# Four graph layers on one core: an early tile for the second aggregation, table rows scaled by ScalarE in three quarters, segments of 32 keys

### What is the reference?

```python
def _lap_mul(A, x):
    d = 1.0 / jnp.sqrt(jnp.sum(A, axis=-1))
    return d[:, None] * (A @ (d[:, None] * x))
z = leaky_relu(_lap_mul(A, x) @ W1 + b1, 0.1)      # first aggregation
sq = jnp.sum(z * z, axis=-1)
d2 = jnp.maximum(sq[:, None] + sq[None, :] - 2.0 * (z @ z.T), 0.0)
S = jnp.exp(-jnp.sqrt(d2 + 1e-10) / 2.0)
S = jnp.where(ranks < 4, S, 0.0)                   # the four nearest nodes of each row
out = _lap_mul(S + A, x) @ W2 + b2                 # second aggregation
```

### What does the change do?

Segments have 32 keys where they had 64. The first tile of the second aggregation is loaded into another buffer (`adj_rows`, which later takes the gathered rows) before the search's key rows are stored, and slot 0 takes the second chunk's first tile at once. In quarters 0 to 2 ScalarE scales the table rows and writes the high f16 part, and VectorE writes the low part later; quarter 3 is as it was.

```diff
@@ -34,7 +34,7 @@
 ATT_SCALE = 1.0 / float(C) ** 0.5
 GRP = 1024
 KROWS = 4
-SEG = 64
+SEG = 32
 NSEG = N // SEG
 LAG = 2
 BPQ = NB // TQ
@@ -284,6 +284,7 @@
                 for t in (adj_rows[:, :], R2[:, 0:N], R2[:, N:2 * N])]
         held = [t.bitcast(f16).rearrange("p (a c n) -> p a c n", a=2, c=TC)
                 for t in (R2[:, 0:N], adj_rows[:, :], work[:, :])]
+        early = held[1]
         part_y = maskb[:, :, :].rearrange("p s n -> p (s n)").bitcast(f32)
         kst = R2[:, :].bitcast(f16).rearrange("p (h n) -> p h n", h=HEADS)
         key_rows = [tiles[:, i, :] for i in range(KROWS)]
@@ -345,6 +346,10 @@
         x_ready = [sem(f"x_ready{k}") for k in range(6)]
         tile_in = [sem(f"tile_in{q}") for q in range(TQ)]
         tile_used = [sem(f"tile_used{q}") for q in range(TQ)]
+        early_in = sem("early_in")
+        early_used = sem("early_used")
+        deg2_inverse = sem("deg2_inverse")
+        high_ready = sem("high_ready")
         kept_in = [sem(f"kept_in{q}") for q in range(RES)]
         y_ready = sem("y_ready")
         y_copied = sem("y_copied")
@@ -432,7 +437,7 @@
 
         def later_loads(k, q):
 
-            n = NCH * (k - K_AGG2)
+            n = NCH * (k - K_AGG2) - (1 if q == 0 and k > K_AGG2 else 0)
             return n if k <= K_HOP1 or q >= RES else n - (k - K_HOP1)
 
         def parts_before(j, p):
@@ -442,6 +447,9 @@
 
         def is_kept(k, q):
             return k >= K_HOP1 and q < RES
+
+        def is_early(k, q):
+            return k == K_AGG2 and q == 0
 
         N_CONSTS = 0
         consts = []
@@ -513,7 +521,7 @@
                 if k == K_AGG2 and isinstance(j, int) and j == 0:
                     sp.wait_ge(y_ready, NCH)
                 elif q < RES:
-                    sp.wait_ge(tile_used[q], j + (first_uses[q] + later_loads(k, q) - (1 if is_kept(k, q) else 0)))
+                    sp.wait_ge(tile_used[q], j + (first_uses[q] + later_loads(k, q) - (1 if is_kept(k, q) or is_early(k, q) else 0)))
                 elif k == K_AGG2:
                     sp.wait_ge(tile_used[q], j + first_uses[q])
                 else:
@@ -540,6 +548,10 @@
                 load_first(2 + i)
             for u in range(TQ, len(first_tiles)):
                 load_first(u)
+            sp.wait_ge(sq_split, NCH)
+            sp.wait_ge(zT_ready, NCH)
+            sp.dma_start(early.rearrange("p a c n -> p (a c n)"), adjT[0:P, :]).then_inc(early_in, 16)
+
             def store_key_row(b):
                 s = b % KROWS
                 sp.wait_ge(keys_copied, (b + 1) * NG)
@@ -555,9 +567,16 @@
                     sp.wait_ge(rows_listed, NB - KROWS + q + 1)
                 else:
                     sp.wait_ge(near_found, NB)
-                load_tile(0, q)
+                load_tile(1 if is_early(K_AGG2, q) else 0, q)
             sp.wait_ge(table_out, 16 * TQ)
-            load_rest(K_AGG2)
+            for q in range(1, TQ):
+                slot_free(K_AGG2, 1, q)
+                load_tile(1, q)
+            with sp.Fori(2, NCH) as j:
+                for q in range(TQ):
+                    slot_free(K_AGG2, j, q)
+                    apart(sp)
+                    load_tile(j, q)
 
 
             def load_mask_rows(b):
@@ -697,6 +716,7 @@
 
 
             pool.wait_ge(table_out, 16 * TQ)
+            pool.wait_ge(early_used, 1)
 
             def gather(b):
                 s = b % BPC
@@ -813,12 +833,15 @@
                     if head and is_kept(k, q):
                         pe.wait_ge(kept_in[q], 16)
                         tile = kept[q]
+                    elif head and is_early(k, q):
+                        pe.wait_ge(early_in, 16)
+                        tile = early
                     elif k == K_AGG1:
                         u = first_tiles.index((j, q))
                         pe.wait_ge(tile_in[u % TQ], 16 * (u // TQ + 1))
                         tile = tiles16[:, u % TQ]
                     else:
-                        n = first_loads[q] + later_loads(k, q) + (0 if is_kept(k, q) else 1)
+                        n = first_loads[q] + later_loads(k, q) + (0 if is_kept(k, q) or is_early(k, q) else 1)
                         pe.wait_ge(tile_in[q], j * 16 + 16 * n)
                         tile = tiles16[:, q]
                     for c in range(TC):
@@ -829,6 +852,8 @@
                         ins.then_inc(y_ready, 1)
                     elif k == K_AGG1:
                         ins.then_inc(tile_used[u % TQ], 1)
+                    elif head and is_early(k, q):
+                        ins.then_inc(early_used, 1)
                     elif not (head and is_kept(k, q)):
                         ins.then_inc(tile_used[q], 1)
 
@@ -1264,6 +1289,17 @@
                 act.dma_start(gtab[part, :].rearrange("(b p) f -> p b f", p=P), by_block(scaled_x[:, part]))\
                     .then_inc(table_out, 16)
 
+            def scale_part(j):
+                act.wait_ge(deg2_inverse, j // CPQ + 1)
+                for b in range(j * BPC, (j + 1) * BPC):
+                    own = slice(b * F, (b + 1) * F)
+                    ins = act.activation(scaled_x[:, own], xres[:, own], ACT.Copy, scale=rdeg2[:, b:b + 1])
+                ins.then_inc(x_scaled, 1)
+                act.wait_ge(x_scaled, j + 1)
+                part = slice(j * CH, (j + 1) * CH)
+                act.activation(operand_of[K_AGG2][0][:, part], scaled_x[:, part], ACT.Copy, scale=SPLIT)\
+                    .then_inc(high_ready, 1)
+
             act.wait_ge(y_ready, NCH)
             act.wait_ge(y_copied, NCH)
             for b in range(NB):
@@ -1273,8 +1309,12 @@
                         weights_near(q)
                     if b == BPQ * q + 14:
                         root_near(q)
-                    if b == BPQ * q + 17:
+                    if b in (BPQ * q + 16, BPQ * q + 17):
+                        scale_part(q * CPQ + b - BPQ * q - 16)
+                    if b == BPQ * q + 18:
                         store_table(q)
+            scale_part((TQ - 2) * CPQ)
+            scale_part((TQ - 2) * CPQ + 1)
             store_table(TQ - 2)
             weights_near(TQ - 1)
             root_near(TQ - 1)
@@ -1468,7 +1508,7 @@
                 if part == 0:
                     dve.wait_ge(mask_rows_in[b % BPC], 16 * (b // BPC + 1))
                     if b == 0:
-                        dve.wait_ge(tile_used[0], first_uses[0] + NCH)
+                        dve.wait_ge(tile_used[0], first_uses[0] + NCH - 1)
                     if b >= 2 * BPC:
                         dve.wait_ge(s_ready, (b // BPC - 1) * NB * 4)
                 o, w = part * N // PARTS, N // PARTS
@@ -1645,6 +1685,9 @@
             def scale_near(q):
                 part = slice(q * BPQ, (q + 1) * BPQ)
                 dve.wait_ge(deg2_root, q + 1)
+                if q < TQ - 1:
+                    dve.reciprocal(rdeg2[:, part], deg[:, part]).then_inc(deg2_inverse, 1)
+                    return
                 link(dve.reciprocal(rdeg2[:, part], deg[:, part]))
                 for j in range(q * CPQ, (q + 1) * CPQ):
                     dve.tensor_tensor(by_block(scaled_x[:, j * CH:(j + 1) * CH]), by_block(xres[:, j * CH:(j + 1) * CH]),
@@ -1652,6 +1695,13 @@
                 dve.wait_ge(x_scaled, (q + 1) * CPQ)
                 for j in range(q * CPQ, (q + 1) * CPQ):
                     split(K_AGG2, j, scaled_x[:, j * CH:(j + 1) * CH])
+
+            def keep_low(q):
+                for j in range(q * CPQ, (q + 1) * CPQ):
+                    hi, lo = (part[:, j * CH:(j + 1) * CH] for part in operand_of[K_AGG2])
+                    dve.wait_ge(high_ready, j + 1)
+                    dve.scalar_tensor_tensor(lo, scaled_x[:, j * CH:(j + 1) * CH], SPLIT, hi,
+                                             ALU.mult, ALU.subtract).then_inc(x_ready[K_AGG2], 1)
 
             link(dve.memset(seg_neg[:, :, :], -1.0e9))
             for b in range(NB):
@@ -1665,6 +1715,9 @@
                         sum_near_weights(q)
                     if b == BPQ * q + 13:
                         scale_near(q)
+                    if b == BPQ * q + 16:
+                        keep_low(q)
+            keep_low(TQ - 2)
             for b in range(NB - LAG, NB):
                 search(b)
             place_near(TQ - 1)
```

### Where does the old version spend its time?

The page is one execution under the profiler, slowest core; times in us unless marked ns, Lnnn a source line. Parts: engine busy times, 40 slices in busy tenths (PEclk is TensorE's granted clock), DMA queues, the critical chain, the costliest instruction groups (busy, mean ns, idle before and its releaser), DMA issues.

```text
span 2851.9 us, 42511 instructions
## 1 busy us (share of the span) xinstructions
PE 2620.0 (92%) x15713; PEld 1323.4 (46%) x15713; DVE 1796.2 (63%) x4007; ACT 1119.3 (39%) x1708; POOL 1015.2 (36%) x1343
## 2 busy tenths in 40 slices
PE   4678888998599889999999999999999999999998
PEld 4455544333244435545454545455544444444444
DVE  7898835799545797696969696979414225521122
ACT  3344411575100446656565656565671001100000
POOL 3000000455577006667666766676770000000000
PEclk7789999999899889999999999999999999999999
DMA  9999993688899412111111111212107979899796
GB/s 341 363 403 355 364 402 117 278 351 318 332 404 404 169 56 89 71 60 71 60 71 60 71 63 69 85 46 93 60 5 312 387 305 382 322 360 388 299 407 283
DMA packets 76937, 647.27 MB, mean 227 GB/s; under 512 B 9777, under 2 KB 17969, under 8 KB 43361
## 3 DMA queue, kind: packets, MB, share of 16 engines
q1 hardware_dynamic: 54944, 559.96, 49.6%
q10 hardware_dynamic: 12992, 71.31, 6.6%
q0 software_dynamic: 8832, 13.81, 1.6%
HBM read 501.38 MB, written 143.65 MB: 226 GB/s over the span
## 4 chain that ended last, share of the span: by engine, by line
PE 67%; DVE 18%; DMA 6%; POOL 5%; issue 3%; ACT 2%; DVEq 0%; ACTq 0%; POOLq 0%; SPq 0%
PE PS L752 9%; PE PS L753 9%; PE PS L754 9%; PE PS L1077 8%; PE PS L984 8%; PE PS L1055 7%; PE PS L1059 6%; DVE work L1594 5%; PE PS L1091 4%; POOL adj_rows L706 3%; DMA adjT_tiles<-tiles 3%; PE PS L745 2%; DVE rs_part L1397 2%; DVE near L1694 2%; POOL maskb L724 1%
## 5 line engine op out<-in xcount | busy, mean ns | idle before, releaser
L1694 DVE CUSTOM_DVE_ANT_0 near<-PS,tiles 128x512 bf16<-128x512 f32 x683 | 454.4, 686 | 60.7 <-PE PS L984 59.5
L724 POOL TENSOR_TENSOR work<-work 128x256 f32<-128x256 f32 x512 | 374.3, 768 | 309.8 <-ACT work L1331 159.2
L724 POOL TENSOR_TENSOR maskb<-maskb 128x256 f32<-128x256 f32 x504 | 369.6, 771 | 162.5 <-PE PS L1077 145.4
L1331 ACT ACTIVATE maskb<-PS,zero 128x512 f32<-128x512 f32 x512 | 331.8, 688 | 197.5 <-PE PS L1059 195.4
L984 PE MATMUL PS<-R,qst 128*128 128x512 f16 x1024 | 387.2, 384 | 20.9 <-DVE rs_part L1694 10.6
L1331 ACT ACTIVATE work<-PS,zero 128x512 f32<-128x512 f32 x512 | 330.5, 688 | 192.9 <-PE PS L1059 192.7
L1055 PE MATMUL PS<-qst,R 128*128 128x256 f16 x2048 | 393.5, 274 | 4.1 <-ACT work L1331 2.8
L752 PE MATMUL PS<-tiles,XA 128*128 128x512 f16 x928 | 357.6, 385 | 41.3 <-DMA tiles<-adjT_tiles 33.0
L1059 PE MATMUL PS<-identb,tiles 128*128 128x256 bf16 x2048 | 391.9, 273 | 0.0
L753 PE MATMUL PS<-tiles,XA 128*128 128x512 f16 x928 | 357.3, 385 | 0.0
L754 PE MATMUL PS<-tiles,XA 128*128 128x512 f16 x928 | 356.0, 384 | 0.0
(11 more groups left out here) (263 smaller groups left out, 3667.7 us busy)
## 6 DMA issues: line engine op xcount, KB each, us to landing
tiles<-adjT_tiles SPq DMA_DIRECT2D x162, 2048.0 KB, 9.8
tiles<-in_adj_dram SPq DMA_DIRECT2D x34, 2048.0 KB, 10.6
key_segments<-tiles SPq DMA_DIRECT2D x32, 2048.0 KB, 6.6
adj_rows<-in_adj_dram SPq DMA_DIRECT2D x29, 2048.0 KB, 7.9
adjT_tiles<-tiles ACTq DMA_DIRECT2D x26, 2048.0 KB, 8.2
adjT_tiles<-R ACTq DMA_DIRECT2D x2, 2048.0 KB, 7.5
adjT_tiles<-adj_rows ACTq DMA_DIRECT2D x2, 2048.0 KB, 7.8
adjT_tiles<-work ACTq DMA_DIRECT2D x2, 2048.0 KB, 7.7
```

Source lines behind the costliest of these rows:

```text
L724: pool.tensor_tensor(even[:, pr, part], even[:, pr, part], odd[:, pr, part], ALU.add).then_inc(paired, 1)
L1331: act.activation(expo[g % 4][:, pr, half * CH:(half + 1) * CH], main_bank(n), ACT.Exp, bias=zero1[:, :], scale=ATT_SCALE / SPLIT ** 2).the ...
L1694: dve.tensor_tensor_reduce(out=junk[n % FIRST_RING], in0=first_bank(n), in1=mask_of(b)[:, t * CH:(t + 1) * CH], scale=1.0, scalar=-3.0e38, ...
```

### How long did it take before?

| what | value |
|---|---|
| time, median of 3 | 2855.12 us (2853.28 to 2855.49) |
| profiled execution: time, span | 2853.73 us, 2851.9 us |
| VectorE busy, 560 to 620 us (search) | 57.69 us |
| ScalarE, GpSimd busy, 560 to 620 | 43.46 us, 31.26 us |
| DMA share, 560 to 620 | 0.93, 366 GB/s |
| TensorE, GpSimd busy, 820 to 880 us (second aggregation) | 58.58 us, 45.36 us |
| DMA share, 820 to 880 | 1.01, 404 GB/s |
| time that the slots' first tile lets TensorE wait | 20.95 us, to 735.02 |

### What did the forecast say?

The prediction took VectorE to bound the search, with gathers issued back to back after it. Gathers 12.5 us earlier plus 3 us of tile backlog made 15.5 us, giving 2839.6 us; it predicted 2840, 2833 to 2848 in 8 cases of 10.

### Faster or slower?

Faster: a run takes 0.5% less time than it did.

The changed kernel takes 2841.03 us (median of 5 runs, 2838.37 to 2842.06) where the kernel before takes 2854.11 us (median of 5). The ratio is 0.995, with a 95% interval from 0.9939 to 0.9961: faster by 0.5%. The profiled execution took 2842.06 us, with a span of 2839.8 us, 12.1 us less than before.

The account below looks back on a forecast made before the run.

Parts of the forecast that it names:

- VectorE sets the pace, and ScalarE takes the scaling without making it wait: Search: VectorE is busy 57.69 of 60 us; ScalarE, busy 43.46 of 60 and some three rows ahead, delays no one.
- The way to a slower kernel: Search: VectorE waits some 7 us for ScalarE in three quarters, TensorE stalls; about 2862 us; slower by over 0.2%: 0.05.
- The scaling is worth 8.4 us on VectorE: Search, scaling and splitting table rows: VectorE gains 2.3 us in each of quarters 0 and 1, 3.8 in quarter 2.
- the low f16 parts that stay on VectorE: Search, quarters 0 and 1: the two low parts left on VectorE were to take some 1.5 us per quarter.
- Shorter scans, with segments of 32 keys for 64, are worth 4 us: Search, VectorE: each block loses 0.26 us on candidates and gains 0.13 on maxima; 32 blocks save about 4 us.
- the gathers, GpSimd's fetches of table rows for the second aggregation, start 12.5 us earlier: Search's end: the savings from scaling and shorter scans together make the second aggregation's gathers start 12.5 us earlier.
- the end of the search as unchanged: Search's end: the fourth quarter and the store of the table were to stay as before.
- The tile of 2 MB loaded early is worth 3 us: Second aggregation: one tile less after the table takes 5.2 us off the DMA backlog; 3 us counted, as issue doesn't shrink.
- The forecast sum of 15.5 us: Whole kernel: gathers starting 12.5 us earlier plus 3 us from the early tile, giving 2839.6 us.

### Why was the prediction right, and which term was off?

The prediction was 2840 us (2833 to 2848), and 2841.03 was measured, 13.1 us below the kernel before. **The main cause is the scaling that left VectorE.** VectorE sets the pace of the search, and with ScalarE's share alone put back on it the kernel took 2848.47 us. In the search VectorE reduces each of 32 blocks of keys to the maxima of segments; from the second of these reductions to the last it took 214.43 us before the change and 201.49 after it, 12.94 less. With the scaling put back it took 210.36, so 8.87 of the 12.94 are the scaling's. Point by point:

- *VectorE sets the pace, and ScalarE takes the scaling without making it wait.* Held. ScalarE spent 11.4 us on it, and VectorE never waited for ScalarE from 540 to 735 us. The way to a slower kernel, VectorE and TensorE held up behind ScalarE, did not show.
- *The scaling is worth 8.4 us on VectorE.* 8.87 by the experiment; the low f16 parts that stay on VectorE took 1.19 us in the second quarter, where 1.5 was forecast.
- *Shorter scans, with segments of 32 keys for 64, are worth 4 us.* 3.27 in the changed kernel: with segments of 64 keys put back alone that stretch took 204.76 us. With the scaling on VectorE, the shorter segments and the early tile together won 4.07 (210.36 for 214.43). At the slope of 1.01 and 1.05 ns per element between the scans of 64 and 256 elements, one of 128 takes 293 or 285 ns; 285 to 295 were measured. The Trainium skill, page "VectorE: DVE Perf Modes", Specifications, gives the engine 0.96 GHz; at one element per cycle that is an estimate of 1.04 ns. The trace agrees, with the slope above.
- *So the gathers, GpSimd's fetches of table rows for the second aggregation, start 12.5 us earlier.* This is the step that was mis-sized. From the second reduction to the first gather the gain is 11.04 us (12.94 less 1.90), and 9.7 by the clock, as the stage before happened to end 1.3 us later. The prediction took the end of the search as unchanged. But the search's last fetch of candidates, which VectorE needs for its last block, was now issued 11.32 us earlier (735.00 for 746.32), and the DMA engines' traffic ended only some 8 us earlier: their share fell to 0.11 from 746 us before the change and to 0.14 from 738 after it. So the fetch met that traffic and landed in 4.27 us instead of 2.30. With one tile load, the third, held back until after the table it landed in 2.25 us, and the stretch from the last reduction to the first gather fell from 24.83 to 22.96 us, what it was before (22.93). So the load is the cause, by itself or through the store of the table's third quarter, which it holds up; the runs don't part these two. Rows of 128 bytes are not the cause: with rows of 256 the fetch took 4.47 us.
- *The tile of 2 MB loaded early is worth 3 us, by a faster landing of the last gathers, while their issue keeps its length.* Held: 163.84 us of issue after 163.89, a landing in 7.97 us after 11.02. Without the early tile alone the landing was back at 11.09 us. The size was luck in part, as the prediction took 3 of the 5.2 us of a whole tile without working out the share. Issue and landing together show it best: 171.70 to 171.97 us in three kernels with the early tile, 174.91 and 174.92 in two without. The whole 5.2 us didn't come: of the 171.81 us from the first gather's issue to the last landing, 163.84 are issue, which one tile less does not shorten.

The forecast sum of 15.5 us stands against 14.14 in the stretches that the change touches. Earlier and later stages took 2.04 us more in this one execution; nothing in the change accounts for them. That the time came within 1.0 us while the gain was 2.4 short is in part luck: the forecast was counted from 2855.12 us, and the kernel before came to 2854.11 with two more runs.

How transfers share the DMA engines can be read from the packets: from 730 to 735 us in the changed kernel the tile loads moved 139 packets of 2.02 MB in all, and the store of the table's third quarter 139 as well, of 0.07 MB. The Trainium skill, page "DMA: Bandwidth & Descriptors", section "Queues, rings and completion order", says that each engine takes turns between its queues packet by packet. The equal counts agree with this.

### What carries over to other kernels?

Work moved from the engine that sets the pace to one with idle time can be worth nearly its whole busy time there, if the rest of it can lie in an existing wait; read the stretch from one repeated instruction to the next to size it. When a stage gets shorter on one engine, look at what was timed to its old end: here transfers that used to be through when the last small fetch was issued now slowed it, and took 1.9 us back. Holding such a load back is no free cure: one tile moved behind the table gave the fetch its 2 us and cost TensorE 16 us of waits, and the kernel took 2845.91 us in its one run.

### What was not expected of the hardware?

An indirect fetch of 128 rows landed in 2.25 to 2.35 us when the DMA engines were nearly idle, and in 4.27 to 4.47 us beside loads of 2 MB and the store that they held up, with rows of 128 and of 256 bytes alike. A store of 512 KB in small packets hardly moves beside such loads: 0.07 MB in 5 us, and then 0.31 MB in 1.8 us once they were through. And the stages ahead of the search, the same in the six kernels traced, let its second reduction start anywhere from 522.21 to 527.94 us, so differences of a few us are safe only when read within a stretch of the trace, not from one execution's end.
